# Softplus through Exp and Ln, key taps ahead of query taps, and query products and lengths placed inside the levels of a triangular inverse

## What was changed

The softplus now takes e^min(u, -u), then Ln with a bias of 1, and the Newton step is gone. The first, dummy Exp (which brings the exponential's table in) stands ahead of the copy of half of xT on ScalarE instead of behind it. Key taps no longer alternate with the small operations of the softplus. On TensorE the key products and key lengths come right behind the decay products and all of the first value projections behind them; the query products move from ahead of the levels into level 3, the query lengths from level 1 to level 5, gate projections from levels 2 to 5 to levels 1, 2 and 4. The last query taps move into levels 1 and 2, the query's Silu and its table load move behind the first copies for the levels, the two copies "high" to level 3, and the eight query columns of AW are formed as 2, 3 and 3 in levels 3, 4 and 5 instead of two in each of levels 2 to 5. On GpSimd the two "middle" copies come ahead of the two triangle masks of DT.

```diff
-Z_GAPS = {2: 0, 3: 1, 4: 2, 5: 3}
-Q_LEVELS = (2, 3, 4, 5)
+Z_GAPS = {1: 1, 2: 2, 4: 3}
+Q_HEADS = {3: ((0,), (1,)), 4: ((2,), (3, 4)), 5: ((5,), (6, 7))}
...
-        AL = [R1[:, 6144:7168], R2[:, 0:1024], R2[:, 2048:3072]]
+        AL = [R1[:, 6144:7168], E_sb[:, EARLY["wq"][0]:EARLY["wkT"][1]], R2[:, 2048:3072]]
+        q_squares = R2[:, 3584:4096].rearrange("p (c t) -> p c t", c=HK)
...
-            o = bank[2][:, k * P:(k + 1) * P] if other else bank[1 if k < 2 else 7][:, k % 2 * P:(k % 2 + 1) * P]
+            o = bank[1 + other if k < 2 else 6][:, k % 2 * P:(k % 2 + 1) * P]
...
-            project(3, range(0, 2))
-
-            def lengths(first, o):
-                for c in range(first, first + HK):
-                    last = nc.tensor.matmul(o[:, c:c + 1], squares[:, c, :], ones[:, 0:1], start=True, stop=True)
+
+            def lengths(o, squared):
+                for c in range(HK):
+                    last = nc.tensor.matmul(o[:, c:c + 1], squared[:, c, :], ones[:, 0:1], start=True, stop=True)
                 last.then_inc(s["n2_done"], 1)
 
             def gram(k, other):
                 return nc.tensor.matmul(gram_at(k, other), qkvT[:, HK + k, :], qkvT[:, HK + k if other == 0 else k, :], start=True, stop=True)
 
+            pe.wait_ge(s["k_done"], 1)
+            gram(0, 0)
+            gram(1, 0).then_inc(s["gram_done"], 1)
+            gram(2, 0)
             pe.wait_ge(s["sq_done"], 1)
-            lengths(HK, bank[6])
-            pe.wait_ge(s["k_done"], 1)
-            pe.wait_ge(s["exp_decay"], 2)
-            for k in range(HK):
-                last = gram(k, 0)
-                if k % 2:
-                    last.then_inc(s["gram_done"], 1)
-            project(3, range(2, 4))
+            lengths(bank[5], squares[:, HK:2 * HK, :])
+            gram(3, 0).then_inc(s["gram_done"], 1)
+            project(3)
 
             def first_transposes(b):
                 pe.wait_ge(s["raw_v"], b + 1)
@@ -689,18 +686,13 @@
                 transposes([(bank[3 + b][:, k * P:(k + 1) * P], AW[:, 4 * b + k, 0, :]) for k in range(4)], s["an_T"])
 
             first_transposes(0)
-            pe.wait_ge(s["silu_done"], 1)
-            for k in range(HK):
-                last = gram(k, 1)
-            last.then_inc(s["gram_done"], 1)
             first_transposes(1)
             pe.wait_ge(s["kn_in"], 1)
 
             def value_transposes(b):
-                pe.wait_ge(s["n2_read"], 1)
                 if b == 1:
-                    pe.wait_ge(s["aq_done"], 8)
-                pe.wait_ge(s["silu_done"], 2 + b)
+                    pe.wait_ge(s["n2_read"], 1)
+                pe.wait_ge(s["silu_done"], 1 + 2 * b)
                 transposes([(bank[1 + b][:, k * P:(k + 1) * P], qkvT[:, 2 * HK + 4 * b + k, :]) for k in range(4)], s["vT_done"])
 
             for lv in range(1, LEVELS):
@@ -713,6 +705,8 @@
                         pe.wait_ge(s["al_high"], b + 1)
                     if lv in (3, 5):
                         pe.wait_ge(s["xc_done"], lv - 3 + b + 1)
+                    if (lv, b) == (1, 1):
+                        project_z(0)
                     pe.wait_ge(s["x_done"], 2 * (lv - 1) + b + 1)
                     for f in range(2):
                         last = nc.tensor.matmul(bank[0 if b == 0 else 7][:, f * P:(f + 1) * P],
@@ -722,9 +716,14 @@
                 for b in range(2):
                     if b == 1 and lv in Z_GAPS:
                         project_z(Z_GAPS[lv])
-                    if b == 1 and lv == 1:
+                    if lv == 3:
+                        pe.wait_ge(s["silu_done"], 2)
+                        gram(2 * b, 1)
+                        gram(2 * b + 1, 1).then_inc(s["gram_done"], 1)
+                    if b == 1 and lv == 5:
                         pe.wait_ge(s["sq_done"], 2)
-                        lengths(0, bank[1])
+                        pe.wait_ge(s["aq_done"], 4)
+                        lengths(bank[2], q_squares)
                     pe.wait_ge(s["t_done"], 2 * (lv - 1) + b + 1)
                     pe.wait_ge(s["xt_done"], 2 * (lv - 1) + b + 1)
                     for g in (2 * b, 2 * b + 1):
...
+            nc.scalar.activation(s_("spare", 1, 2), s_("eps", 3, 4), ACT.Exp).then_inc(s["act_chain"], 1)
+            chain[0] += 1
             act.wait_ge(s["x_T"], 1)
             nc.scalar.activation(half(xT, 1), bank[6][:, 0:P], ACT.Copy, scale=s_("w1p", 1, 2)).then_inc(s["xz_copied"], 1)
 
-            link(nc.scalar.activation(s_("spare", 1, 2), s_("eps", 3, 4), ACT.Exp))
             act.wait_ge(s["tables_in"], 16)
             act.wait_ge(s["u_ready"], 1)
-            link(nc.scalar.activation(s_("au"), s_("u"), ACT.Abs))
-            nc.scalar.activation(s_("sp"), s_("au"), ACT.Exp, scale=-1.0).then_inc(s["ln1p_exp"], 1)
+            nc.scalar.activation(s_("sp"), s_("kap"), ACT.Exp).then_inc(s["exp_u"], 1)
+            act.wait_ge(s["exp_u"], 1)
+            nc.scalar.activation(s_("f"), s_("sp"), ACT.Ln, bias=s_("eps", 3, 4)).then_inc(s["ln1p_done"], 1)
             for i in range(2):
                 for k in range(4):
                     act.wait_ge(s["proj_bank"], 1 + k // 2 if i == 0 else 3)
@@ -988,36 +989,32 @@
                     last = nc.scalar.activation(qkvT[:, n, :], raw_at(i, k), ACT.Copy, scale=conv_w[:, n, 3:4])
                     if (i, k) == (0, 1):
                         last.then_inc(s["tap0_done"], 1)
-                        act.wait_ge(s["ln1p_first"], 1)
-                        nc.scalar.activation(s_("f"), s_("ms"), ACT.Exp).then_inc(s["ln1p_exp"], 1)
                 last.then_inc(s["tap0_done"], 1)
                 if i == 0:
+                    act.wait_ge(s["ba_read"], 1)
                     link(nc.scalar.activation(s_("beta"), s_("ba", 0, HV), ACT.Tanh, scale=0.5))
                     nc.scalar.activation(s_("beta"), s_("beta"), ACT.Identity, scale=-0.5, bias=s_("marks", 7, 8)).then_inc(s["tanh_kb"], 1)
-            act.wait_ge(s["proj_bank"], 4)
-            nc.scalar.activation(rawv[:, 0:4, :], bank[3][:, :].rearrange("p (h t) -> p h t", h=4), ACT.Copy).then_inc(s["raw_v"], 1)
+
+            def raw_values(b):
+                act.wait_ge(s["proj_bank"], 4 + b)
+                nc.scalar.activation(rawv[:, 4 * b:4 * b + 4, :], bank[3 + b][:, :].rearrange("p (h t) -> p h t", h=4), ACT.Copy).then_inc(s["raw_v"], 1)
 
             def decays(b):
                 act.wait_ge(s["decay_done"], b + 1)
                 nc.scalar.activation(DT[:, 4 * b:4 * b + 4, :], bank[0 if b == 0 else 7][:, :].rearrange("p (h t) -> p h t", h=4),
                                      ACT.Exp).then_inc(s["exp_decay"], 1)
 
-            def square(i, done):
-                at = slice(4 * CHANNELS[i], 4 * CHANNELS[i] + 4)
-                nc.scalar.activation(squares[:, at, :], qkvT[:, at, :], ACT.Square).then_inc(s["sq_done"], 1)
+            def square(out, at):
+                nc.scalar.activation(out, qkvT[:, at, :], ACT.Square).then_inc(s["sq_done"], 1)
 
             act.wait_ge(s["conv_done"], 1)
             nc.scalar.activation(bank[5][:, :].rearrange("p (k t) -> p k t", k=HK), qkvT[:, HK:2 * HK, :], ACT.Tanh, scale=0.5).then_inc(s["tanh_kb"], 1)
+            raw_values(0)
+            act.wait_ge(s["k_done"], 1)
+            square(squares[:, HK:2 * HK, :], slice(HK, 2 * HK))
             decays(0)
-            act.wait_ge(s["k_done"], 1)
-            square(0, 1)
             decays(1)
-            nc.scalar.activation(s_("spare", 1, 2), s_("eps", 3, 4), ACT.Silu).then_inc(s["act_chain"], 1)
-            chain[0] += 1
-            act.wait_ge(s["conv_done"], 2)
-            nc.scalar.activation(qkvT[:, 0:HK, :], qkvT[:, 0:HK, :], ACT.Silu).then_inc(s["silu_done"], 1)
-            act.wait_ge(s["proj_bank"], 5)
-            nc.scalar.activation(rawv[:, 4:8, :], bank[4][:, :].rearrange("p (h t) -> p h t", h=4), ACT.Copy).then_inc(s["raw_v"], 1)
+            raw_values(1)
 
             def gate_up_hi(i):
                 w, b = GATE_UP[i]
@@ -1050,20 +1047,24 @@
                 act.wait_ge(s["aw_done"], 4 * b + 4)
                 nc.scalar.activation(low_order(AL[0], b), AW[:, 4 * b:4 * b + 4, 0, :].rearrange("p h (m l) -> p h m l", l=8), ACT.Copy)\
                     .then_inc(s["al_low"], 1)
-            act.wait_ge(s["silu_done"], 1)
-            square(1, 2)
+            nc.scalar.activation(s_("spare", 1, 2), s_("eps", 3, 4), ACT.Silu).then_inc(s["act_chain"], 1)
+            chain[0] += 1
 
             def keep_high(b):
 
                 nc.scalar.activation(high_order(AL[2], b), AW[:, 4 * b:4 * b + 4, 0, :], ACT.Copy).then_inc(s["al_high"], 1)
 
             copy_xt(1)
-            act.wait_ge(s["n2_done"], 2)
-            keep_high(0)
             silu_v(0)
             copy_xt(2)
             keep_columns(2)
+            act.wait_ge(s["conv_done"], 2)
+            nc.scalar.activation(qkvT[:, 0:HK, :], qkvT[:, 0:HK, :], ACT.Silu).then_inc(s["silu_done"], 1)
             copy_xt(3)
```

(144 more changed lines are left out.)

## The computation

```python
qkvz = x @ W_qkvz
q, k, v, z = jnp.split(qkvz, [KEY_DIM, 2 * KEY_DIM, 2 * KEY_DIM + VAL_DIM], axis=-1)
b, a = jnp.split(x @ W_ba, 2, axis=-1)
beta = jax.nn.sigmoid(b)
g = -jnp.exp(A_log) * jax.nn.softplus(a + dt_bias)
mixed = jax.nn.silu(causal_dwconv(jnp.concatenate([q, k, v], axis=-1), conv_w))   # 4 taps
q, k, v = ...                              # 4 heads of q and k, 8 of v, 128 wide; each q, k head serves two
q = q * rsqrt(sum(q * q) + EPS) * DK ** (-0.5)
k = k * rsqrt(sum(k * k) + EPS)
core = gated_delta_rule(q, k, v, g, beta)  # a scan over 128 time steps
```

## Where the time went without the edit

| what | value |
|---|---|
| median of 3 runs | 227.96 us (227.94 to 228.12) |
| the profiled execution's own time | 228.22 us |
| its span in the profile | 226.4 us |
| PE busy (matmul) | 218.4 us, 96% |
| PEld busy (weight load) | 193.8 us, 86% |
| DVE busy | 144.3 us, 64% |
| ACT busy | 146.9 us, 65% |
| POOL busy | 133.4 us, 59% |
| granted TensorE clock | 9 tenths or more in every slice (mean 1.0) |
| chain that ended last | PE 82%, DVE 8%, ACT 4%, issue 1%, DMA 1%, POOL 1% |

### One profiled run, no edit

How to read it: one execution, slowest core, us unless ns; L and a number is a source line. 1 busy time by engine, 2 the same in 40 slices (tenths; PEclk the granted TensorE clock), 3 DMA queues, 4 the chain that set the end, 5 groups by cost and what they waited for, 6 DMA issues and landing times.

```text
span 226.4 us, 4198 instructions
## 1 busy us (share of the span) xinstructions
PE 218.4 (96%) x1552; PEld 193.8 (86%) x1552; DVE 144.3 (64%) x348; ACT 146.9 (65%) x265; POOL 133.4 (59%) x87
## 2 busy tenths in 40 slices
PE   7999999999999999999989999989999999999994
PEld 6747888888888888989879999876799999999993
DVE  3146666666666668666986776355225579788783
ACT  3368887777777779348876676782326758677570
POOL 1139888888899888831799956540002525555550
PEclk9999999999999999999999999999999999999999
DMA  6999999999999904999400000001981678960000
GB/s 213 384 426 418 419 408 417 406 420 419 418 416 416 390 22 135 431 338 418 173 0 1 1 3 0 3 0 22 388 336 19 214 324 292 410 229 0 3 0 23
DMA packets 8532, 52.94 MB, mean 234 GB/s; under 512 B 953, under 2 KB 1217, under 8 KB 6466
## 3 DMA queue, kind: packets, MB, share of 16 engines
q1 hardware_dynamic: 8496, 52.68, 58.7%
q10 hardware_dynamic: 18, 0.01, 0.0%
HBM read 52.56 MB, written 0.13 MB: 233 GB/s over the span
## 4 chain that ended last, share of the span: by engine, by line
PE 82%; DVE 8%; ACT 4%; issue 1%; DMA 1%; POOL 1%; ACTq 0%; DVEq 0%; POOLq 0%
PE psum L502 27%; PE psum L584 13%; PE psum L850 8%; PE psum L497 7%; PE psum L560 6%; PE psum L718 3%; PE psum L731 3%; PE psum L761 2%; PE psum L493 1%; PE psum L801 1%; PE psum L601 1%; DMA early_sb<-in_early 1%; DVE smalls L1201 1%; DVE ctxT_hi L1251 1%; ACT ring L1051 1%
## 5 line engine op out<-in xcount | busy, mean ns | idle before, releaser
L400 POOL TENSOR_TENSOR ctx_lo<-ring,ctx_hi 128x1792 fp32r<-128x1792 f32 x13 | 52.6, 4046 | 13.4 <-ACT ctx_hi L919 13.4
L485 POOL TENSOR_TENSOR h_lo<-ring,h_hi 128x512 fp32r<-128x512 f32 x16 | 24.7, 1543 | 45.2 <-ACT h_hi L1141 39.1
L502 PE MATMUL psum<-late_sb,work 128*128 128x448 f32 x68 | 27.8, 541 | 0.0
L502 PE MATMUL psum<-xT,late_sb 128*128 128x128 f32 x224 | 26.4, 276 | 0.1
L502 PEld LDWEIGHTS psum<-xT,late_sb 128*128 128x128 f32 x224 | 25.6, 192 | 0.3 <-DVE xT L1507 0.3
L1201 DVE TENSOR_REDUCE smalls<-psum 128x1 f32<-128x896 f32 x14 | 15.3, 1092 | 14.7 <-PE psum L560 9.1
L926 ACT ACTIVATE probsT_hi<-psum 128x512 fp32r<-128x512 f32 (+1 forms) x26 | 12.7, 541 | 16.3 <-PE psum L497 16.2
L919 ACT ACTIVATE ctx_hi<-ring 128x1792 fp32r<-128x1792 f32 x13 | 22.1, 1702 | 1.5 <-DMA ring<-in_ctx 1.5
L1225 DVE TENSOR_TENSOR probsT_lo<-psum,probsT_hi 128x512 fp32r<-128x512 f32 (+1 forms) x26 | 15.0, 619 | 6.6 <-ACT probsT_hi L926 6.6
L502 PEld LDWEIGHTS psum<-late_sb,work 128*128 128x128 f32 x68 | 11.9, 190 | 7.9 <-issue 7.8
L497 PE MATMUL psum<-early_sb,work 128*128 128x128 f32 x115 | 16.1, 273 | 0.3 <-ACT work L1089 0.2
(11 more groups left out here) (288 smaller groups left out, 514.6 us busy)
## 6 DMA issues: line engine op xcount, KB each, us to landing
late_sb<-in_ctx_T SPq DMA_DIRECT2D x14, 896.0 KB, 11.6
ring<-in_ctx SPq DMA_DIRECT2D x14, 896.0 KB, 10.6
late_sb<-in_late SPq DMA_DIRECT2D x10, 825.0 KB, 11.5
late_sb<-in_experts SPq DMA_DIRECT2D x8, 1024.0 KB, 6.3
late_slots<-in_experts SPq DMA_DIRECT2D x8, 1024.0 KB, 7.2
early_sb<-in_early SPq DMA_DIRECT2D x1, 512.0 KB, 3.7
early_sb<-in_early SPq DMA_DIRECT2D x1, 465.0 KB, 8.4
work<-in_levels SPq DMA_DIRECT2D x1, 416.0 KB, 10.2
```

The costliest lines, as they stand in the source:

```text
L400: nc.gpsimd.tensor_tensor(ctxNv[1][:, r % 2], ring[:, r], ctxNv[0][:, r % 2], ALU.subtract).then_inc(s["ctx_lo"], 1)
L485: nc.gpsimd.tensor_tensor(hT[1][:, e % 2, at, :], h32[:, at, :], hT[0][:, e % 2, at, :], ALU.subtract).then_inc(s["h_lo_done"], 1)
L502: last = nc.tensor.matmul(o, lhs(c), rhs(c), start=(c == 0), stop=(c == n - 1))
```

## Measured

Run time went up by 0.99%.

The kernel after takes 234.17 us (median of 13 runs, 229.34 to 234.93) beside 232.55 us of the kernel before (13 runs, 227.70 to 233.62). Both medians hold runs in which the cross attention ahead of the change took about 5 us longer, and all times that follow are of the other runs, the comparable ones; on these the ratio is 1.0099, with a 95% interval of 1.0062 to 1.0136: slower by 1.0%, some 2.3 us, where I had forecast 0.2%.

The account below looks back on a forecast made before the run. It took TensorE's queue as nearly full where the change acts. Minus 0.5 us to the end of level 1 plus 1.1 us in the levels gave plus 0.6 us, less a little slack: 228.4 us, range 227.2 to 229.0 us.

Parts of the forecast that it names:

- minus 0.5 us: Up to the end of level 1: of key columns starting 0.7 us earlier, some 0.5 us gain survives.
- plus 1.1 us: Levels behind level 1: 0.55 for query products, 0.35 for query lengths, 0.2 for ScalarE's work running into level 4.
- The shorter softplus hardly matters: Ahead of the decay products: they waited only 0.40 us for GpSimd, so a shorter softplus hardly reaches the end.
- a further table load does no harm: Logarithm on ScalarE: even with one more table load, at 1.28 us, the rates come early enough.
- The columns of the keys: VectorE ahead of level 1: five query-tap operations instead of nine, key products first on TensorE; columns start 0.7 us earlier.
- 0.5 us survives level 1: Level 1: Silu's 1.28 us load, behind two copies, holds back the first transposed copy; some 0.5 of 0.7 us survives.
- query products in level 3: TensorE, level 3: four query products, about 1.0 us, replace a gate projection of 0.45 us: plus 0.55.
- query lengths in level 5: TensorE, level 5: query lengths, some 0.8 us without overlap, replace another gate projection: plus 0.35.
- ScalarE's queue in level 4: ScalarE: a square and both high copies, 2.9 us in a row, run into level 4: plus 0.2.
- The clock: TensorE's granted clock: the prediction names no change of it and gives it no term.
- The rival of the forecast: Waits in the levels absorb the query products, the table load falls into idle time: 227.2 us; no separate chance given.

## Afterwards

### Why the prediction was wrong

The forecast was 228.4 us, slower by 0.2%, within 227.2 to 229.0 us. The side was right, the size was not: the ratio is 1.0099 (1.0062 to 1.0136), some 2.3 us, and the lowest run of the kernel after is 229.34 us.

**The main cause** of the measured loss is two delays on the way to the keys that the forecast had at nothing, and a fall of TensorE's clock in the longer waits that they leave. With both delays taken out (one operand back in PSUM, and no logarithm) the kernel took 227.80 to 228.47 us in four runs, beside 228.02 us of the kernel before on the same chip.

Level 1 is the first of the levels in which the triangular inverse is built. The prices are in us of the stretch from the first normalisation to the residual add: 49.55 before, 51.14 after at full clock, 52.66 after with the clock fallen.

- A multiplication of 8 columns on VectorE waits for GpSimd. The change moved one of its operands, the reciprocal of the key lengths, from PSUM to SBUF, and it takes 1.17 us instead of 0.16, ending 0.02 us after GpSimd's operation of 1.26 us. This move alone, made in the kernel before, costs 0.87 us of the stretch and 0.5 to 0.6 us of the time; undone in the kernel after it brings the stretch from 51.14 to 50.60 us, and the mean clock of that kernel was 0.999 or more in all 11 runs. It brings only 0.5 us there because ScalarE's table load for Silu, which the change moved behind the copies for level 1, then takes over as the limit: with that load early again as well, the stretch is 50.14 us.
- The logarithm loads a table of its own, 1.28 us, and the Tanh behind it another. With a Tanh in place of the logarithm, no load at either, and the PSUM operand, the stretch is 49.70 us instead of 50.60: 0.9 us. By the chain of work it is the logarithm's load that delays the keys.
- The granted clock falls to 0.50 for 3.4 us in 5 of 8 comparable runs, behind waits of TensorE in which it was busy for 1.65 of 3.5 us. It costs 1.5 us. With idle products in the waits none of 6 runs had it, which makes the waits its likely condition; but a trace of the same kernel with the same waits kept its clock, and what decides between the two stays open.

These prices overlap in part and don't add up exactly: each delay hides some of the next.

In the forecast's own terms: it summed minus 0.5 us for the work up to the end of level 1 and plus 1.1 us for the levels behind it. **The step that failed is the minus 0.5 us.** At full clock level 1 starts 0.89 us late and itself gains 0.25 us (3.41 us against 3.66), so that term is plus 0.6 us; the levels behind cost plus 0.95 us. The clock, which had no term, adds 1.5 us where it falls.

Now the steps of the prediction.

1. *The shorter softplus hardly matters, since the decay products waited only 0.40 us for GpSimd; a further table load does no harm.* The first half held: the wait was gone and projections set the pace. The second half **failed**. I followed the load only along the rates. It stands just as much ahead of ScalarE's first key copies, and so of the key taps: these started 7.06 us into the stretch instead of 6.36, the keys were ready 0.5 us later, and the key products waited 0.66 us. Without the loads that wait was zero. The Trainium skill, page "ScalarE: Activation LUTs", section "Table sets: the hidden batching unit", says that ln and then exp need one load as one set has both. Here the Exp comes first, and the trace shows a load at the Exp and another at the Ln, 1.28 us each; the measurement decides.
2. *The columns of the keys (the products of keys with keys times the decays) start 0.7 us earlier.* **Failed**, and the largest miss. They started 15.40 us into the stretch instead of 14.53, 0.9 us later. The order of the work that was to bring the gain does bring it: without the loads and with the PSUM operand they started at 13.47 us, 1.1 us earlier than before. I priced the three small operations in between at what they took before and read the new operand as a mere change of name. The Trainium skill, page "SBUF — State Buffer", section "SBUF: two separate sides", says that a VectorE operation with two SBUF inputs and a GpSimd operation that reads SBUF lock each other out for a whole instruction. By that rule the multiplication waits for the end of the running one, and the trace agrees: it ends at 113.87 us against GpSimd's 113.85, and at 113.88 against 113.85 in the kernel before with that move alone.
3. *Of the gain, 0.5 us survives level 1, as the Silu's load holds it back by 0.2.* There was no gain to hold back. In the kernel after as it is, level 1 at full clock lasts no longer than before, and the load costs next to nothing. With the multiplication mended the load does bind as I said, and costs 0.5 us rather than 0.2, shown by moving it.
4. *The levels cost 1.1 us more: query products in level 3 plus 0.55, query lengths in level 5 plus 0.35, ScalarE's queue in level 4 plus 0.2.* This held: plus 0.45, 0.46 and 0.25 us in the profile after, less 0.17 in level 2. It is what put the forecast on the right side.
5. *The clock.* I took full speed for granted, as before it is 1.0 throughout. Nothing in my sum asked what a longer wait of TensorE would do to it. That is 1.5 us in 5 of 8 runs and most of the width of the interval.

The rival of the forecast, that the waits in the levels would absorb the query products (227.2 us), found no support: levels 3 to 5 became 1.2 us longer.

### What to carry to other kernels

Read a diff for where operands live, not only for order: here a tiny VectorE operation with both inputs in SBUF lasted until GpSimd's running operation ended (1.17 us), and one operand in PSUM avoided it (0.16 us). Follow a new table load along everything behind it in ScalarE's queue, and look for it in the trace even where two functions are said to share a table. When a change lengthens TensorE's waits, ask for the price of the clock too, and compare several runs, since here it fell in 5 of 8 only.

### What the runs showed of the hardware

- A VectorE multiplication of 128x8 took 0.16 us with one operand in PSUM in the middle of a GpSimd operation (113.13 us, inside 113.01 to 114.27), and 1.02 and 1.17 us with both in SBUF, each time until 0.02 to 0.03 us after GpSimd's end. Two SBUF inputs alone are not slow: a 128x8 multiplication of the kernel before with both in SBUF, at 106.01 us, while GpSimd stood idle, took 0.16 us.
- The clock doesn't fall in every run of one kernel: a mean of 0.993 or 1.0, 1.6 us apart in time (231.0 and 229.4 us). With eight idle products of 0.22 us each in the waits it did not fall in 6 comparable runs, at no cost in the stretch (51.15 and 51.16 us against 51.14).
- Three functions in a row, Exp, Ln and Tanh, brought three table loads of 1.28 us, against one for Exp, Exp and Tanh before.
